# A twelve-stage decoder on one core: where the layer norms' pair sums are made, and how gamma and beta are applied

## The chip, the cores and the metric
One core of a Trainium2 chip runs the whole program in one launch. The metric is the device time of that core in microseconds: the median of three runs before the change is 2526.31 us (2524.64 to 2528.68).

## The reference
The input x is 8 sequences of 256 tokens with 256 channels, all in float32. Four layers of three sublayers each (self attention or a stand-in for it, cross attention on a 77-token context, and a mixture of experts) are applied as `x = x + f(_layernorm(x, axis=-1), ...)`, twelve in all. The norm is

```python
m = jnp.mean(x, axis=axis, keepdims=True)
v = jnp.var(x, axis=axis, keepdims=True)
return (x - m) / jnp.sqrt(v + eps)
```

Two expert sublayers, those of layers 1 and 3, end in a second norm of their own output, with weights: `(out - mu) / jnp.sqrt(var + eps) * gamma + beta`. So there are 14 norms, 12 without weights and 2 with them.

## The kernel before
Activations lie with channels on the partitions: `x` and `xn` are 128 partitions by KT = 2 channel tiles by 2048 tokens. A norm works on NCH = 4 chunks of CH = 512 tokens, and a chunk of both channel tiles is 1024 elements a partition. Every stage is one block of five instruction streams (TensorE, VectorE, ScalarE, GpSimd, and SyncE for DMAs), each in its own written order, joined by counting semaphores; blocks are divided by a barrier. Eleven stages run the class `Norm` at the head of their block. The first stage and the two weighted norms run the function `layernorm` in a block of its own, where `affine` holds gamma and beta (DMAs from L204). `layernorm(..., affine=...)` reads `xn` and adds its result to `x` (`dst`).

A norm has these steps per chunk:
1. pair: the two channel tiles are added (L334 in `Norm`, L280 and L265 in `layernorm`). Chunks 0 and 1 are added on VectorE, chunks 2 and 3 on GpSimd.
2. mean: TensorE multiplies the pair by a matrix of 1/256 (L346, L233), two passes a chunk in the trace, and so sums over partitions into PSUM.
3. subtraction on VectorE (L398, L284), one operand in PSUM.
4. square on ScalarE (L380, L251), then the two tiles' squares are added on GpSimd (L390, L269).
5. variance on TensorE (L353, L216), eight passes a chunk, square root (`deviation`) on ScalarE (L374, L245), reciprocal on VectorE (L405, L291), and the scale is spread over the partitions by TensorE transposes (L360, L224).
6. product on VectorE (L414, L300). With weights: one tensor_scalar per channel tile for gamma and beta (L306), then the addition to `x` (L309).

The order on each engine matters. VectorE: two pairs, four subtractions, reciprocals 0 and 1, product 0, reciprocal 2, product 1, and so on. ScalarE: squares 0, 1, 2, deviation 0, square 3, deviations 1, 2, 3. TensorE: four means, then variance 0, variance 1, spread 0, variance 2, spread 1, variance 3, spreads 2 and 3. GpSimd: two pairs, in cross attention the memset of `v_sb` (L498) and in other stages smaller memsets, then the four sums of squares. In cross attention TensorE puts half of the key projection (L521) between the means and the variances. In the first stage SyncE issues DMAs that zero scratch arrays, and waits for them at the end of the block.

Of the kernel before, what the change touches and what calls it, by code (L numbers as in the profile page):

```python
# [17 lines left out]
KT = D // P  # L18
# [146 lines left out]
def layernorm(core, name, src, dst, affine=None, parts=None, preload=()):  # L165
# [10 lines left out]
    with Stage(core, name) as st:  # L176
# [7 lines left out]
        table = st.buf("sqrt_table", [P, 1])  # L184
        later_pair_done = st.count("later_pair_done")
        pair_done, pair_square_done = st.count("pair_done"), st.count("pair_square_done")
# [11 lines left out]
        with nc.Block() as block:  # L198
# [13 lines left out]
            def _(pe):  # L212
# [15 lines left out]
                for c in range(NCH):  # L228
                    if c < NCH // 2:
                        pe.wait_ge(pair_done.sem, pair_done.at(c + 1))  # L230
                    else:
                        pe.wait_ge(later_pair_done.sem, later_pair_done.at(c - NCH // 2 + 1))
                    nc.tensor.matmul(ps[:, MEAN + c, :], core.mean_w[:], pair[:, c, :],  # L233
                                     start=True, stop=True).then_inc(mean_done.sem, 1)
# [6 lines left out]
            @block.scalar  # L241
            def _(act):
                def deviation(c):
                    act.wait_ge(var_done.sem, var_done.at(c + 1))
                    nc.scalar.activation(std[:, c], ps[:, VAR + c, 0:CT], ACT.Sqrt,  # L245
                                         bias=core.eps[:, 0:1]).then_inc(std_done.sem, 1)

                nc.scalar.activation(table[:], core.eps[:], ACT.Sqrt)
                for c in range(NCH):
                    act.wait_ge(centre_done.sem, centre_done.at(c + 1))  # L250
                    nc.scalar.activation(square[:, c], centred[:, :, tokens(c)], ACT.Square).then_inc(square_done.sem, 1)  # L251
                    if c >= 2:
                        deviation(c - 2)
                deviation(NCH - 2)
                deviation(NCH - 1)
                if parts is not None:
                    for c in range(NCH):
                        act.wait_ge(normed.sem, normed.at(c + 1))
                        nc.scalar.activation(parts[0][:, :, tokens(c)], dst[:, :, tokens(c)],
                                             ACT.Copy).then_inc(split_high.sem, 1)  # L260

            @block.gpsimd
            def _(pool):
                for c in range(NCH // 2, NCH):
                    nc.gpsimd.tensor_tensor(pair[:, c], src[:, 0, tokens(c)], src[:, 1, tokens(c)],  # L265
                                            ALU.add).then_inc(later_pair_done.sem, 1)
                for c in range(NCH):
# [10 lines left out]
            def _(dve):  # L278
                for c in range(NCH // 2):
# [14 lines left out]
                for c in range(NCH):  # L294
# [4 lines left out]
                    scale = ps[:, MEAN + c:MEAN + c + 1, :].to_broadcast([P, KT, CH])  # L299
                    scaled = nc.vector.tensor_tensor(centred[:, :, tokens(c)], centred[:, :, tokens(c)], scale, ALU.mult)  # L300
                    if affine is None:
                        scaled.then_inc(normed.sem, 1)
                        continue
                    chain.link(dve, scaled)
                    for k in range(KT):
                        ins = nc.vector.tensor_scalar(centred[:, k, tokens(c)], centred[:, k, tokens(c)],  # L306
                                                      gb[:, 0, k:k + 1], gb[:, 1, k:k + 1], ALU.mult, ALU.add)
                    chain.link(dve, ins)
                    nc.vector.tensor_tensor(dst[:, :, tokens(c)], dst[:, :, tokens(c)], centred[:, :, tokens(c)],  # L309
                                            ALU.add).then_inc(normed.sem, 1)  # L310


class Norm:
    CT = CH // P

    def __init__(self, st, src, dst, square=None, pairs=None):
# [6 lines left out]
        self.table = st.buf("sqrt_table", [P, 1])  # L323
        self.pair_done, self.later_pair_done = st.count("pair_done"), st.count("later_pair_done")
        self.mean_done, self.centre_done = st.count("mean_done"), st.count("centre_done")
# [6 lines left out]

    def add_pair(self, engine, c):
        return engine.tensor_tensor(self.pair[:, c], self.src[:, 0, self.tokens(c)], self.src[:, 1, self.tokens(c)], ALU.add)  # L334

    def later_pairs(self, pool):
        for c in range(NCH // 2, NCH):
            self.add_pair(self.nc.gpsimd, c).then_inc(self.later_pair_done.sem, 1)

    def means(self, pe):  # L340
        for c in range(NCH):
            if c < NCH // 2:
                pe.wait_ge(self.pair_done.sem, self.pair_done.at(c + 1))
            else:
                pe.wait_ge(self.later_pair_done.sem, self.later_pair_done.at(c - NCH // 2 + 1))
            self.nc.tensor.matmul(self.core.psum[:, c, :], self.core.mean_w[:], self.pair[:, c, :],  # L346
                                  start=True, stop=True).then_inc(self.mean_done.sem, 1)
# [45 lines left out]
    def centre(self, dve):  # L393
        for c in range(NCH // 2):
            self.add_pair(self.nc.vector, c).then_inc(self.pair_done.sem, 1)
        for c in range(NCH):
            dve.wait_ge(self.mean_done.sem, self.mean_done.at(c + 1))
            self.nc.vector.tensor_tensor(self.dst[:, :, self.tokens(c)], self.src[:, :, self.tokens(c)],  # L398
# [19 lines left out]
def cross_attention(core, name, w, mask=None):  # L418
# [9 lines left out]
    with Stage(core, name) as st:  # L428
# [55 lines left out]
        with nc.Block() as block:  # L484
# [11 lines left out]
            def _(pool):  # L496
                norm.later_pairs(pool)
                nc.gpsimd.memset(v_sb[:], 0.0).then_inc(v_zeroed.sem, 1)  # L498
# [341 lines left out]
def self_attention(core, name, w):  # L840
# [8 lines left out]
    with Stage(core, name) as st:  # L849
# [49 lines left out]
        with nc.Block() as block:  # L899
# [10 lines left out]
            def _(pool):  # L910
                norm.later_pairs(pool)
                nc.gpsimd.memset(ones[:], 1.0).then_inc(ones_filled.sem, 1)
# [733 lines left out]
def linear_mixture(core, name, w):  # L1646
# [10 lines left out]
    with Stage(core, name) as st:  # L1657
# [29 lines left out]
        with nc.Block() as block:  # L1687
# [11 lines left out]
            def _(pool):  # L1699
                norm.later_pairs(pool)  # L1700
                norm.pair_squares(pool)
# [178 lines left out]
def spiking_mixture(core, name, w, best_first):  # L1880
# [10 lines left out]
    with Stage(core, name) as st:  # L1891
# [69 lines left out]
        with nc.Block() as block:  # L1961
# [11 lines left out]
            def _(pool):  # L1973
                norm.later_pairs(pool)
                norm.pair_squares(pool)
# [320 lines left out]
def routed_mixture(core, name, kind, w, route_tables, mode, select_bias=None, store=None):  # L2296
# [11 lines left out]
    with Stage(core, name) as st:  # L2308
# [97 lines left out]
        with nc.Block() as block:  # L2406
# [40 lines left out]
            def _(pool):  # L2447
# [12 lines left out]

                norm.later_pairs(pool)
                nc.gpsimd.memset(ones[:], 1.0).then_inc(ones_set.sem, 1)
# [497 lines left out]
def linear_attention(core, name, w):  # L2960
# [10 lines left out]
    with Stage(core, name) as st:  # L2971
# [56 lines left out]
        with nc.Block() as block:  # L3028
# [11 lines left out]
            def _(pool):  # L3040
                norm.later_pairs(pool)
                nc.gpsimd.memset(v[:], 1.0)
# [292 lines left out]
def memory_filter(core, name, w):  # L3335
# [9 lines left out]
    with Stage(core, name) as st:  # L3345
# [31 lines left out]
        with nc.Block() as block:  # L3377
# [20 lines left out]
            def _(pool):  # L3398
                norm.later_pairs(pool)
                nc.gpsimd.memset(p[:, :, :, 0:PAD], 0.0).then_inc(padded.sem, 1)  # L3400
# [257 lines left out]
```

## Time and profile before

| | |
|---|---|
| median of three runs | 2526.31 us |
| profiled execution, own time | 2527.89 us |
| its span, first to last instruction | 2526.0 us |
| mean granted TensorE clock | 0.922 |
| instructions | 45572 |
| DMA over the span | 284.85 MB, mean 113 GB/s |

The profile is one execution. Each engine's busy time counts its own instructions; an engine that waits for a semaphore is idle. TensorE has two rows, PE for matmuls and PEld for loading weights. A granted clock of 1.0 is 2.4 GHz and of 0.5 is 1.2 GHz. "x2" in a row of the timeline means that two instructions of one kind are merged; the bracket gives the idle time before the first and what ended it.

### The profile page before, as it was taken

Reading aid. Unit: us, or ns where it says so; the run is one execution under the profiler, and the core shown is the slowest. Engines: PE = TensorE matmul, PEld = TensorE weight load, DVE = VectorE, ACT = ScalarE, POOL = GpSimd, SP = SyncE. Lnnn points to the kernel's source line nnn. Section 1 sums busy time; section 2 is a strip of 40 time slices with the busy share of each in tenths; the row PEclk is TensorE's granted clock in tenths of the full one; section 3 lists DMA queues with packets and bytes.
Section 4 is the critical chain, followed back from the end, with each engine's and each line's share of the span. In section 5 each row is a group of like instructions: output and inputs, shape, how many; then the busy total and the mean of one; then the engine's idle time right before and its main releaser. Section 6 shows DMA issues by size and latency. Waiting matters only on the chain. (4 is left out here: it accounts for less than half of the span.)

```text
span 2526.0 us, 45572 instructions
## 1 busy us (share of the span) xinstructions
PE 2226.5 (88%) x18648; PEld 1629.1 (64%) x18648; DVE 1298.3 (51%) x1668; ACT 1009.4 (40%) x1791; POOL 560.2 (22%) x384
## 2 busy tenths in 40 slices
PE   5899988989887889978888699997899898799995
PEld 3566666667565663333465599996666665699993
DVE  3555536866684962238787422223677586311114
ACT  2566655630353544531165112111566564333331
POOL 1322311030332320011101222222344301222221
PEclk7899998989997989988998799997899998799996
DMA  6999970010000010006102566664000003455543
GB/s 214 319 327 324 334 221 18 1 35 1 26 2 20 2 51 1 1 0 137 33 2 106 184 218 220 217 220 164 3 2 2 18 1 139 149 176 182 188 150 106
DMA packets 209066, 284.85 MB, mean 113 GB/s; under 512 B 18496, under 2 KB 190160, under 8 KB 197216
## 3 DMA queue, kind: packets, MB, share of 16 engines
q1 hardware_dynamic: 201376, 261.48, 32.2%
q0 software_dynamic: 7488, 20.46, 2.4%
q8 instruction: 153, 2.51, 0.4%
q14 instruction: 49, 0.40, 0.1%
HBM read 201.56 MB, written 71.17 MB: 108 GB/s over the span
## 5 line engine op out<-in xcount | busy, mean ns | idle before, releaser
L2500 PE MATMUL psum<-L_ffn_tile_in,L_ffn_first 128*128 128x128 f32 x2964 | 346.7, 276 | 0.0
L2500 PEld LDWEIGHTS psum<-L_ffn_tile_in,L_ffn_first 128*128 128x128 f32 x2964 | 340.4, 193 | 0.1
L2546 PE MATMUL psum<-L_ffn_second,L_ffn_places 128*128 x1092 | 248.8, 379 | 1.2 <-DVE L_ffn_tile_out L2839 0.7
L2546 PEld LDWEIGHTS psum<-L_ffn_second,L_ffn_places 128*128 128x128 f32 x1092 | 201.5, 190 | 26.2 <-issue 2.0
L695 ACT COPY L_xattn_probsT<-psum 77x512 f32<-77x512 f32 x256 | 135.8, 581 | 96.2 <-PE psum L570 96.1
L2458 POOL DMA_INDIRECT L_ffn_out_rows<-L_ffn_tile_out,L_ffn_put_at x78 | 77.2, 989 | 427.9 <-ACT L_ffn_tile_out L2659 224.8
L2652 ACT ACTIVATE L_ffn_places<-psum,L_ffn_first 128x128 f32<-128x128 f32 x312 | 89.4, 370 | 191.9 <-PE psum L2500 191.9
L2839 DVE TENSOR_SCALAR L_ffn_tile_out<-psum,L_ffn_slot 128x256 f32<-128x256 f32 x39 | 18.9, 484 | 248.6 <-PE psum L2546 248.6
L570 PE MATMUL psum<-identity,L_xattn_probs 128*77 128x128 f32 x1024 | 138.4, 279 | 4.9 <-ACT L_xattn_probsT L695 4.9
L1344 POOL TENSOR_TENSOR L_attn_scores<-L_attn_scores,L_attn_max 128x1024 f32<-128x1024 f32 (+1 forms) x32 | 87.8, 2751 | 231.2 <-DVE L_attn_max L1609 231.2
L570 PEld LDWEIGHTS psum<-identity,L_xattn_probs 128*77 128x77 f32 x1024 | 115.0, 148 | 24.5 <-issue 15.8
L2814 DVE TENSOR_SCALAR L_ffn_rows_in<-L_ffn_rows_in,L_ffn_slot 128x256 f32<-128x256 f32 x39 | 13.8, 353 | 212.1 <-DMA L_ffn_rows_in<-L_ffn_token_rows,L_ffn_take_at 211.9
L920 POOL TENSOR_TENSOR L_attn_scores<-L_attn_scores,L_attn_max 128x1024 f32<-128x1024 f32 (+1 forms) x32 | 87.4, 2751 | 121.1 <-DVE L_attn_max L1135 121.1
L1605 DVE TENSOR_TENSOR L_attn_scores<-psum,L_attn_scores 128x1024 f32<-128x1024 f32 (+1 forms) x32 | 56.3, 1758 | 94.2 <-DMA L_attn_scores<-rel_scores 63.1
L753 DVE TENSOR_REDUCE L_xattn_max<-psum 128x16 f32<-128x1232 f32 x48 | 69.1, 1439 | 56.9 <-PE psum L556 56.0
L581 PE MATMUL psum<-L_xattn_probsT,L_xattn_v 77*32 77x256 f32 x1024 | 82.1, 392 | 14.4 <-DVE L_xattn_y L787 13.8
L767 DVE TENSOR_REDUCE L_xattn_sums<-L_xattn_probs 128x16 f32<-128x1232 f32 x64 | 91.2, 1428 | 4.4 <-ACT L_xattn_probs L688 4.4
L334 POOL TENSOR_TENSOR attn_channel_tiles_added<-x_residual 128x512 f32<-128x512 f32 x14 | 21.7, 1569 | 315.7 <-POOLq L1687 105.9
L688 ACT ACTIVATE L_xattn_probs<-L_xattn_scores 128x1232 f32<-128x1232 f32 x64 | 79.0, 1234 | 28.2 <-DVE L_xattn_scores L760 23.3
L2639 ACT ACTIVATE L_ffn_act_out<-psum 128x512 f32<-128x512 f32 x39 | 23.3, 598 | 164.5 <-PE psum L2500 164.5
L1567 ACT COPY _attn_probs_by_distanceT<-psum 128x512 f32<-128x512 f32 x96 | 56.3, 586 | 80.0 <-PE psum L1414 79.5
L2452 POOL DMA_INDIRECT L_ffn_rows_in<-L_ffn_token_rows,L_ffn_take_at x78 | 76.0, 974 | 34.2 <-issue 23.2
(446 smaller groups left out, 4576.7 us busy)
## 6 DMA issues: line engine op xcount, KB each, us to landing
L_ffn_first<-in_L_ffn_first SPq DMA_DIRECT2D x39, 1408.0 KB, 6.1
L_ffn_first<-in_L_ffn_first SPq DMA_DIRECT2D x39, 1028.0 KB, 4.8
rel_scores<-L_attn_by_distance SPq DMA_DIRECT2D x16, 1024.0 KB, 9.5
L_attn_scores<-rel_scores SPq DMA_DIRECT2D x16, 1024.0 KB, 7.6
rel_probs<-L_attn_probs SPq DMA_DIRECT2D x16, 1024.0 KB, 8.6
L_attn_probs_by_distance<-rel_probs SPq DMA_DIRECT2D x16, 1024.0 KB, 7.4
L_attn_lagged<-L_attn_projected SPq DMA_DIRECT2D x64, 140.0 KB, 3.2
rel_scores<-L_attn_by_distance SPq DMA_DIRECT2D x16, 512.0 KB, 8.5
```

The costliest lines, as they stand in the source:

```text
L570: mm = nc.tensor.transpose(ps[0:SC, T_BANK + a, o:o + P], src, core.ident[:])
L581: mm = nc.tensor.matmul(ps[j * ROWS:(j + 1) * ROWS, Y_BANK, blk * S:(blk + 1) * S], lhs, pT[:, quad % 2, j, :], start=(c == 0), stop=(c == ...
L688: nc.scalar.activation(p_sb[:, g % 2, :], s_sb[:, g % 2, :], ACT.Exp).then_inc(exped.sem, 1)
L695: nc.scalar.copy(pT[:, quad % 2, 2 * a:2 * a + 2, :].rearrange("p j s -> p (j s)"), ps[0:SC, T_BANK + a, :]).then_inc(turned.sem, 1)
L767: nc.vector.tensor_reduce(sums[:, blk * NJ:(blk + 1) * NJ].rearrange("p j t c -> p (j t c)"), p_sb[:, g % 2].rearrange("p (a s) -> p a s", ...
L920: nc.gpsimd.tensor_tensor(tile, tile, top[:, u % SLOTS, :].rearrange("p (h o) -> p h o", o=1) .to_broadcast([P, 2 * NJ, size(u) // (2 * NJ)]),
L1344: nc.gpsimd.tensor_tensor(tile, tile, top[:, u % SLOTS, :].rearrange("p (h o) -> p h o", o=1) .to_broadcast([P, 2 * NJ, size(u) // (2 * NJ)]),
L2452: nc.gpsimd.indirect_dma_start(rows_in[:, b, :], None, token_rows[:, :], bass.IndirectOffsetOnAxis(take_at[:, i:i + 1], 0)).then_inc(gathe ...
L2458: nc.gpsimd.indirect_dma_start(out_rows[:, :], bass.IndirectOffsetOnAxis(put_at[:, i:i + 1], 0), y_sb[:, i % 2, :], None).then_inc(scatter ...
L2500: mm = nc.tensor.matmul(ps[:, bank, o:o + P], first[:, i % W1_BUFS, src[k]:src[k] + P], xT[:, i % 2, k, :], start=(k == 0), stop=(k == KT ...
L2546: mm = nc.tensor.matmul(ps[:, Y_BANK, 0:D], h[:, i % 2, m, :], second[:, bass.ds(e * (MT * D) + m * D, D)], start=(m == 0), stop=(m == MT ...
L2652: nc.scalar.activation(h[:, i % 2, m, :], ps[:, base + m // 4, m % 4 * P:(m % 4 + 1) * P], ACT.Gelu, bias=first[:, i % W1_BUFS, bias:bias ...
```

## The change
All four pairs are added on VectorE: pairs 0 and 1 ahead, pair 2 ahead of subtraction 1, and pair 3 ahead of subtraction 2. GpSimd's two additions, their semaphore and the calls of `later_pairs` in seven stages' functions go. In the weighted norms ScalarE adds beta straight to `x`, chunk by chunk, each ahead of that chunk's square; VectorE applies gamma and the spread scale in one instruction per channel tile, then waits for beta and adds the result to `x`.

```diff
 @block.tensor, means
-                    if c < NCH // 2:
-                        pe.wait_ge(pair_done.sem, pair_done.at(c + 1))
-                    else:
-                        pe.wait_ge(later_pair_done.sem, later_pair_done.at(c - NCH // 2 + 1))
+                    pe.wait_ge(pair_done.sem, pair_done.at(c + 1))
 @block.scalar
+                def add_beta(c):
+                    act.wait_ge(loaded.sem, loaded.at(32))
+                    for k in range(KT):
+                        ins = nc.scalar.activation(dst[:, k, tokens(c)], dst[:, k, tokens(c)], ACT.Identity,
+                                                   bias=gb[:, 1, k:k + 1])
+                    ins.then_inc(shifted.sem, 1)
...
                 for c in range(NCH):
+                    if affine is not None:
+                        add_beta(c)
                     act.wait_ge(centre_done.sem, centre_done.at(c + 1))
 @block.gpsimd
-                for c in range(NCH // 2, NCH):
-                    nc.gpsimd.tensor_tensor(pair[:, c], src[:, 0, tokens(c)], src[:, 1, tokens(c)],
-                                            ALU.add).then_inc(later_pair_done.sem, 1)
 @block.vector
+                for c in range(NCH // 2):
+                    add_pair(c)
                 for c in range(NCH):
+                    if 1 <= c and c + 1 < NCH:
+                        add_pair(c + 1)
                     dve.wait_ge(mean_done.sem, mean_done.at(c + 1))
...
-                    chain.link(dve, scaled)
                     for k in range(KT):
-                        ins = nc.vector.tensor_scalar(centred[:, k, tokens(c)], centred[:, k, tokens(c)],
-                                                      gb[:, 0, k:k + 1], gb[:, 1, k:k + 1], ALU.mult, ALU.add)
+                        ins = nc.vector.scalar_tensor_tensor(out=centred[:, k, tokens(c)], in0=centred[:, k, tokens(c)],
+                                                             scalar=gb[:, 0, k:k + 1], in1=ps[:, MEAN + c, :],
+                                                             op0=ALU.mult, op1=ALU.mult)
                     chain.link(dve, ins)
+                    dve.wait_ge(shifted.sem, shifted.at(c + 1))
                     nc.vector.tensor_tensor(dst[:, :, tokens(c)], dst[:, :, tokens(c)], centred[:, :, tokens(c)],
                                             ALU.add).then_inc(normed.sem, 1)
```

The class `Norm` gets the same order in `centre` and the same single wait in `means`.

## Rows read from the trace of the kernel before

**Rows 1.** The page, busy us, share of the span, instructions.
```profile
PE 2226.5 (88%) x18648; PEld 1629.1 (64%) x18648; DVE 1298.3 (51%) x1668; ACT 1009.4 (40%) x1791; POOL 560.2 (22%) x384
```
**Rows 2.** Stretches: start to end, us, busy by engine, PE clock, DMA share, GB/s.
```profile
649.69:665.14 15.45, 13.36 (x59) 9.07 (x60) 12.27 (x14) 8.04 (x12) 8.69 (x8) 0.78 0.35 104
...
2122.45:2140.24 17.79, 15.02 (x56) 10.44 (x56) 12.58 (x14) 7.92 (x12) 8.28 (x7) 0.60 0.90 353
...
sum 251.20, PE 207.65 PEld 146.59 DVE 189.34 ACT 106.42 POOL 133.34; mean PE 14.83 PEld 10.47 DVE 13.52 ACT 7.60 POOL 9.52
```
**Rows 3.** Timeline by engine, norm at 2122.45: start, duration, instruction, [idle before].
```profile
2122.45 2.36 DVE L334 TENSOR_TENSOR L_ffn_tokens<-x_residual 128x512 f32<-128x512 f32 x2 [0.32 <-PEq L484]
2125.31 1.22 DVE L398 TENSOR_TENSOR x_normed<-x_residual,psum 128x1024 f32<-128x1024 f32 x1 [0.49 <-PE psum L346]
...
2128.72 2.35 DVE L398 TENSOR_TENSOR x_normed<-x_residual,psum 128x1024 f32<-128x1024 f32 x2 [0.49 <-PE psum L346]
2131.22 0.18 DVE L405 RECIPROCAL L_ffn_rstd<-L_ffn_std 128x4 f32<-128x4 f32 x1
...
2123.20 6.61 PE L346 MATMUL psum<-L_ffn_tokens,mean_weights 128*128 128x512 f32 x8 [1.98 <-DVE L_ffn_tokens L334]
...
2140.38 1.08 PE L2557 MATMUL psum<-x_normed,L_ffn_wg 128*32 128x512 f32 x4 [1.75 <-DVE x_normed L414]
...
2122.84 3.10 POOL L334 TENSOR_TENSOR L_ffn_tokens<-x_residual 128x512 f32<-128x512 f32 x2 [123.49 <-POOLq L484]
...
2127.70 1.27 POOL L390 TENSOR_TENSOR L_ffn_tokens<-L_ffn_lane_match 128x512 f32<-128x512 f32 x1 [1.61 <-ACT L_ffn_lane_match L380]
```
**Rows 4.** All instructions of L334: ns minimum, median, maximum, first and last start.
```profile
L334 DVE TENSOR_TENSOR attn_channel_tiles_added<-x_residual x14: 684/694/1755, 384.8 to 1987.8; 128x512 f32<-128x512 f32 x14
L334 POOL TENSOR_TENSOR attn_channel_tiles_added<-x_residual x14: 1263/1586/1723, 385.1 to 1989.0; 128x512 f32<-128x512 f32 x14
```
**Rows 5.** Timeline by engine, norm at 1243.95.
```profile
1246.24 4.78 DVE L398 TENSOR_TENSOR x_normed<-x_residual,psum 128x1024 f32<-128x1024 f32 x4
1252.79 0.18 DVE L405 RECIPROCAL L_xattn_rstd<-L_xattn_std 128x4 f32<-128x4 f32 x1 [1.78 <-ACT L_xattn_std L374]
...
1246.37 2.84 PE L346 MATMUL psum<-attn_channel_tiles_added,mean_weights 128*128 128x512 f32 x6 [0.54 <-DVE attn_channel_tiles_added L334]
```
**Rows 6.** Timeline by engine, norm at 925.50.
```profile
927.79 1.21 DVE L398 TENSOR_TENSOR x_normed<-x_residual,psum 128x1024 f32<-128x1024 f32 x1
930.03 1.22 DVE L398 TENSOR_TENSOR x_normed<-x_residual,psum 128x1024 f32<-128x1024 f32 x1 [1.04 <-PE psum L346]
...
927.92 4.36 PE L346 MATMUL psum<-_ffn_channel_tiles_added,mean_weights 128*128 128x512 f32 x6 [0.55 <-DVE _ffn_channel_tiles_added L334]
```
**Rows 7.** First norm's end: timeline, and SyncE's waits (total, times, longest us).
```profile
22.96 3.09 SPq L207 DMA_DIRECT2D rel_probs<-mask_and_zero  x2
...
24.86 2.35 DVE L300 TENSOR_TENSOR x_normed<-x_normed,psum 128x1024 f32<-128x1024 f32 x2 [0.48 <-PE psum L224]
...
SPq L198 <- DMA rel_probs<-mask_and_zero: 2.3, 1, 2.3
```
**Rows 8.** Timeline, weighted norm at 1113.97, VectorE's chunk 0 and the next.
```profile
1123.35 1.22 DVE L300 TENSOR_TENSOR L_ffn_out_centred<-L_ffn_out_centred,psum 128x1024 f32<-128x1024 f32 x1 [0.48 <-PE psum L224]
1124.61 1.00 DVE L306 TENSOR_SCALAR L_ffn_out_centred<-L_ffn_out_centred,L_ffn_out_gamma_beta 128x512 f32<-128x512 f32 x2
1125.65 1.23 DVE L309 TENSOR_TENSOR x_residual<-x_residual,L_ffn_out_centred 128x1024 f32<-128x1024 f32 x1
...
1126.88 1.19 DVE L300 TENSOR_TENSOR L_ffn_out_centred<-L_ffn_out_centred,psum 128x1024 f32<-128x1024 f32 x1
```
**Rows 9.** Groups by form (busy us, mean ns, idle before); landing of the gamma_beta DMAs.
```profile
L3495 DVE SCALAR_TENSOR_TENSOR x_residual<-psum,L_attn_b,x_residual 128x512 f32<-128x512 f32 x8 | 5.7, 749 | 5.5 <-PE psum L3430 5.5
L3464 ACT ACTIVATE L_attn_projected<-psum,L_attn_b 128x512 f32<-128x512 f32 x8 | 5.5, 690 | 11.3 <-PE psum L3442 11.3
DMA to landing us min/median/max: 1.7/1.8/2.1
```
**Rows 10.** Timeline of ScalarE, norm at 1137.60, first row and first Identity.
```profile
1137.58 0.20 ACT L377 ACTIVATE L_attn_sqrt_table<-ln_eps 128x1 f32<-128x1 f32 x1 [10.01 <-PEq L198]
...
1154.03 0.69 ACT L3464 ACTIVATE L_attn_projected<-psum,L_attn_b 128x512 f32<-128x512 f32 x1 [4.16 <-PE psum L3442]
```

More of the change, by code:

```diff
@@ L184, in layernorm @@
         table = st.buf("sqrt_table", [P, 1])
-        later_pair_done = st.count("later_pair_done")
+        shifted = st.count("beta_added")
         pair_done, pair_square_done = st.count("pair_done"), st.count("pair_square_done")
@@ L278, in _, with add_pair @@
             def _(dve):
-                for c in range(NCH // 2):
+                def add_pair(c):
                     nc.vector.tensor_tensor(pair[:, c], src[:, 0, tokens(c)], src[:, 1, tokens(c)],
                                             ALU.add).then_inc(pair_done.sem, 1)
+                for c in range(NCH // 2):
+                    add_pair(c)
                 for c in range(NCH):
+                    if 1 <= c and c + 1 < NCH:
+                        add_pair(c + 1)
                     dve.wait_ge(mean_done.sem, mean_done.at(c + 1))
@@ L299, in _ @@
                     scale = ps[:, MEAN + c:MEAN + c + 1, :].to_broadcast([P, KT, CH])
-                    scaled = nc.vector.tensor_tensor(centred[:, :, tokens(c)], centred[:, :, tokens(c)], scale, ALU.mult)
                     if affine is None:
-                        scaled.then_inc(normed.sem, 1)
+                        nc.vector.tensor_tensor(centred[:, :, tokens(c)], centred[:, :, tokens(c)], scale,
+                                                ALU.mult).then_inc(normed.sem, 1)
                         continue
-                    chain.link(dve, scaled)
                     for k in range(KT):
-                        ins = nc.vector.tensor_scalar(centred[:, k, tokens(c)], centred[:, k, tokens(c)],
-                                                      gb[:, 0, k:k + 1], gb[:, 1, k:k + 1], ALU.mult, ALU.add)
+                        ins = nc.vector.scalar_tensor_tensor(out=centred[:, k, tokens(c)], in0=centred[:, k, tokens(c)],
+                                                             scalar=gb[:, 0, k:k + 1], in1=ps[:, MEAN + c, :],
+                                                             op0=ALU.mult, op1=ALU.mult)
                     chain.link(dve, ins)
+                    dve.wait_ge(shifted.sem, shifted.at(c + 1))
                     nc.vector.tensor_tensor(dst[:, :, tokens(c)], dst[:, :, tokens(c)], centred[:, :, tokens(c)],
@@ L323, in __init__ @@
         self.table = st.buf("sqrt_table", [P, 1])
-        self.pair_done, self.later_pair_done = st.count("pair_done"), st.count("later_pair_done")
+        self.pair_done = st.count("pair_done")
         self.mean_done, self.centre_done = st.count("mean_done"), st.count("centre_done")
@@ L331, in tokens, with add_pair @@
         return slice(c * CH, (c + 1) * CH)
[L333 to L338, printed above, removed]
+    def add_pair(self, c):
+        self.nc.vector.tensor_tensor(self.pair[:, c], self.src[:, 0, self.tokens(c)], self.src[:, 1, self.tokens(c)],
+                                     ALU.add).then_inc(self.pair_done.sem, 1)
     def means(self, pe):
         for c in range(NCH):
[L342 to L345, printed above, removed]
+            pe.wait_ge(self.pair_done.sem, self.pair_done.at(c + 1))
             self.nc.tensor.matmul(self.core.psum[:, c, :], self.core.mean_w[:], self.pair[:, c, :],
@@ L394, in centre @@
         for c in range(NCH // 2):
-            self.add_pair(self.nc.vector, c).then_inc(self.pair_done.sem, 1)
+            self.add_pair(c)
         for c in range(NCH):
+            if 1 <= c and c + 1 < NCH:
+                self.add_pair(c + 1)
             dve.wait_ge(self.mean_done.sem, self.mean_done.at(c + 1))
@@ L496, in _ @@
             def _(pool):
-                norm.later_pairs(pool)
                 nc.gpsimd.memset(v_sb[:], 0.0).then_inc(v_zeroed.sem, 1)
@@ L910, in _ @@
             def _(pool):
-                norm.later_pairs(pool)
                 nc.gpsimd.memset(ones[:], 1.0).then_inc(ones_filled.sem, 1)
@@ L1699, in _ @@
             def _(pool):
-                norm.later_pairs(pool)
                 norm.pair_squares(pool)
@@ L1973, in _ @@
             def _(pool):
-                norm.later_pairs(pool)
                 norm.pair_squares(pool)
@@ L2459, in scatter @@
                                                  y_sb[:, i % 2, :], None).then_inc(scattered[i % 2].sem, 16)
-                norm.later_pairs(pool)
                 nc.gpsimd.memset(ones[:], 1.0).then_inc(ones_set.sem, 1)
@@ L3040, in _ @@
             def _(pool):
-                norm.later_pairs(pool)
                 nc.gpsimd.memset(v[:], 1.0)
@@ L3398, in _ @@
             def _(pool):
-                norm.later_pairs(pool)
                 nc.gpsimd.memset(p[:, :, :, 0:PAD], 0.0).then_inc(padded.sem, 1)
```

## The prediction, made blind
> **What bounds the kernel now.** First the page's busy times: PE 88%, VectorE 51%, ScalarE 40%, GpSimd 22% [rows 1]. Every stage is a program block with a barrier, so VectorE's half-empty average says nothing of a norm, which opens each of the twelve stages (two more follow an expert stage): there PE, VectorE and ScalarE take turns. The table by stretches gives 14 norms, 251.2 us in all, mean DVE 13.5 us and PE 14.8 us busy in each, and PE at a granted clock of 0.60 and 0.78 in the two shown [rows 2]. So a norm is a serial chain on the path, on a TensorE that is often at its lower level, 1.2 GHz. I therefore read its instructions in order of time, engine by engine.
>
> In the norm at 2122.45 [rows 3] all eight mean matmuls run without a gap, 6.61 us, about 0.85 us a piece (the lower level); the subtractions start 1.7 us apart, each 0.49 us after VectorE fell idle, and wait for PE. GpSimd's two additions overlap VectorE's second one. What that costs is in the line's own answer: VectorE's pair takes 684 ns at best and 1755 ns at worst, GpSimd's 1263 to 1723 [rows 4]. The collision costs VectorE 1.07 us, but here PE is still in mean 0 until 2.6 us after the start, and the second pair, done at 2.36, is not late. The norm at 1243.95 [rows 5] is the opposite: PE is at 2.4 GHz (2.84 us for six), VectorE runs four subtractions back to back (4.78 us) and bounds the means. The norm at 925.50 [rows 6] is mixed: two fast matmuls, a gap, six in 4.36 us.
>
> **The change, part by part.** Times below are from the start of a norm's first addition.
>
> *Pairs moved from GpSimd to VectorE.* VectorE gains two additions of 0.69 us per norm; its second one loses the 1.07 us collision. Per norm that is a wash in busy time, but not in order: pair 2 now stands behind subtraction 0 and pair 3 behind subtraction 1, while GpSimd had both by 3.5 us (2122.84 + 3.10). A new collision arises: GpSimd's first sum of squares runs 5.25 to 6.52 [rows 3], just where pair 3 falls.
>
> (1) Norms that start at the low level and have no gap: walk 2122.45. Pairs at 0 to 1.3; mean 0 is done as before, subtraction 0 at 2.86 to 4.08. Pair 2 4.0 to 4.7. Subtraction 1 at 4.6 (was 4.56). Mean 2 starts at 4.75 instead of 4.32. Pair 3 could start at 5.75 but GpSimd reads until 6.52; in the old collision VectorE's addition ended 0.55 us after GpSimd's (2.36 against 1.8), so pair 3 ends at 7.1. Subtraction 2 starts at 7.0 (was 6.27), mean 3 at 7.15 (was about 6.03), subtraction 3 at 8.26 if PE is at the high level (was 7.41). Square 2, deviation 0, reciprocal 0, and the scale chain follow at that distance: +0.85 us. Bounds: 0.4 (pair 2 alone, no collision) and 1.7 (mean 3 at 0.85 a piece too). Four such norms stand in the twelve non-weighted ones that count: 384.77, 1137.60, 1753.87, 2122.45: +3.4.
>
> The Trainium skill, page "SBUF — State Buffer", section "SBUF: two separate sides", says that this port pair is an exclusive lock held for the whole instruction by whoever starts first. The trace agrees (0.55 us after GpSimd's end). Were it instead a shared bandwidth, pair 3 would lose only its share of the overlap and the four norms would cost about 0.3 us less each.
>
> (2) The norm at 1243.95: VectorE's line was 2.36, then four subtractions to 7.06. New: it waits for mean 0 until 1.96 (was free to start at 2.29), subtraction 0 to 3.2, pair 2 to 3.8, subtraction 1 to 4.9, pair 3 waits for GpSimd's sum of squares 0 (about 4.35 + 1.27 = 5.6) and ends 6.15. Mean 3 starts at 6.2, where it started at 4.24 before. PE's first key projection (L521) stands behind it, then variance 0, on which reciprocal 0 waited 1.78 us [rows 5]. So all of it moves: +2.0 us. Bounds 0.7 (no collision, pair 3 early) and 2.8.
>
> (3) The mixed ones, walked on 925.50: subtraction 0 now starts at 1.96 instead of 2.29, subtraction 1 at 3.7 instead of 4.53, subtraction 3 at 7.3 instead of 7.1. Sum of squares 1 is earlier by 0.8 us, the reciprocals later by 0.2; PE's variance and spread queue stands between: +0.1 us. Bounds -0.5 and +1. Six norms (515.52, 649.69, 785.43, 925.50, 1366.12, 1987.19): +0.6.
>
> (4) The first norm: SP issues the zeroing DMAs of its block until 26.05 and then waits 2.3 us for them, to 28.35, while VectorE is done at 27.21 [rows 7]. A cover of about 1.1 us hides the 1 us of delay: 0. If the cover is short, +0.5.
>
> (5) GpSimd starts its memsets and squares 3.1 us earlier. Its first square sum waits for ScalarE in most norms: nothing, save in cross attention, where its memset had held it; there PE's L521 stands ahead anyway.
>
> *Weighted norms* (1113.97 and 2494.91). Removed per chunk: a 1.22 us product, two tensor_scalar of 1.00 together; kept: the 1.23 us addition [rows 8]. Added: two scalar_tensor_tensor with a PSUM operand; the nearest row is L3495 at 749 ns [rows 9], so 1.42 for two that overlap by 0.08. One chunk, 3.50 us from 1123.35 to 1126.88, becomes about 2.75: -3.0 us per norm over four chunks. Bounds 0.55 a piece (tensor_scalar) and 0.75.
> Against it: ScalarE gets eight additions of beta. L3464, Identity with bias over 512, takes 690 ns [rows 9] (from PSUM; SBUF-to-SBUF not shown): 1.25 us for a chunk. Gamma and beta land 1.8 us after issue [rows 9], at about 2.2 to 2.5, so the first runs 2.6 to 3.85. They stand ahead of each square in ScalarE's queue, and deviations stand behind squares: square 2 ends at 9.15, deviation 0 at 9.4 (was 7.35), beta 3 to 10.55, square 3 to 11.55, deviation 1 at 11.75. VectorE asks for reciprocals 0 and 1 before its first product; that one started at 9.38 and now starts at 12.0: +2.6. Net -0.4 for 1113.97; the same walk from the slow start gives 12.4 instead of 10.0, net -0.6. Together -1.0. Bounds: -3 (beta at 0.5 us, hidden) and +3 (products no faster). No table load comes with Identity: in the stage at 1137.6 Sqrt and L3464 run with none between [rows 10]; were it otherwise, 1.28 us would be paid at each of eight changes in a norm.
>
> *TensorE's clock.* In all three walks PE now has gaps ahead of means 2 and 3. The rows show what was there when the level rose: means without a gap. The norm at 0.78 lasts 15.45 us, the one at 0.60 17.79 [rows 2], 2.3 us more. Three norms (649.69, 1137.60, 1243.95) run mostly at the high level, and I take it that one of them loses these 2.3 us. Bounds: -2 (a later grant speeds the variances instead) and +6.9.
>
> **The sum.** 3.4 + 2.0 + 0.6 + 0 - 1.0 + 2.3 = +7.3 us. The profiled execution took 2527.89 us (span 2526.05), 1.6 above the median of the three timed runs, so the median should be 2526.3 + 7.3 = 2533.6 us. What follows a norm waits for its last product (L2557, 1.75 us idle [rows 3]) or in PE's queue, so a norm's delay is the stage's.
>
> **The rivals.**
> A, nothing to be seen (25%): PE's variance and spread queue absorbs the late pairs as in (3), and the weighted norms give 2 to 3 us each. For it: reciprocals 1 to 3 wait for ScalarE and PE, not for subtractions. Against: reciprocal 0 starts 0.15 us after subtraction 3 in 2122.45. About +1: 2527.
> B, faster (20%): what the collision held is the path. In the mixed and fast norms mean 1 waited for the contended second pair (0.55 us of idle PE in 925.50). If seven norms gain 0.5 us and pair 3 slips in ahead of GpSimd, and the weighted ones 3 us each: -9.5, about 2517.
> C, clock lost widely (15%): a gap ahead of means 2 and 3 keeps PE low in all three fast norms and through L521 in the others: 5 + 6.9 + 3 = +15, about 2541. It decides from the point where the mean matmuls last over 7 us from first to last.
> D, it does less than it says: if ScalarE's beta lands late or VectorE waits for it in every chunk, the weighted norms are slower by 3 us each: 2540. Its chance is inside the 40% of mine, which with C makes slower 55%.
> The forecast itself has 40%. Range 2518 to 2545, with the likeliest case's own 2529 to 2540. A difference of 0.2% (5 us) is about what this measurement tells from none: faster 0.20, same 0.25, slower 0.55.
>
> **What would show it.** VectorE's second addition at 0.69 us in all norms. Pair 3 at 0.69 alone or up to 1.3 behind GpSimd; subtraction 3 at 8.3 in 2122.45's norm and near 7.3 in 925.50's. Mean 3 two microseconds later in 1243.95's. In the weighted ones a first product about 2.6 us later and a chunk of 2.75 us. The sum of the fourteen norms near 258 us, and nothing changed between them. I am wrong if the norms' sum is at or below 251 us, or if it grows and the time doesn't.

## The result and the profile after

The changed kernel is slower: 2543.31 us (median of 20 runs) against 2527.36 us for the kernel before (20 runs); the ratio is 1.0058, interval 1.0045 to 1.0072, or 11 to 18 us. The profiled execution took 2544.45 us (span 2542.6), 16.6 us over that of the kernel before. The forecast was 2533.6 us in a range of 2518 to 2545: the direction and the range held, but the growth forecast (7.3 us) was half of what was measured (15).

The page's busy times of the changed kernel, which answer to [rows 1]:

```profile
PE 2233.1 (88%) x18648; PEld 1630.3 (64%) x18648; DVE 1304.9 (51%) x1688; ACT 1016.4 (40%) x1807; POOL 517.7 (20%) x356
```

GpSimd lost 28 instructions and 42.5 us, VectorE gained only 6.6 us for 20 more instructions. By busy time nothing speaks against the change. The stretches of the norms do (start to end, us, busy by engine, PE clock, DMA share, GB/s), as [rows 2] for the kernel before:

```profile
656.12:676.52 20.40, 18.02 (x59) 12.79 (x60) 13.36 (x16) 8.10 (x12) 5.66 (x6) 0.58 0.26 79
...
1126.46:1148.58 22.12, 13.88 (x56) 10.49 (x56) 18.94 (x24) 11.07 (x18) 5.08 (x4) 0.69 0.01 0
1148.90:1167.38 18.48, 16.99 (x59) 11.39 (x60) 13.33 (x17) 5.24 (x9) 9.14 (x7) 0.59 0.14 35
1257.40:1274.76 17.36, 14.21 (x68) 10.27 (x69) 13.13 (x16) 7.72 (x15) 7.74 (x5) 0.90 0.17 46
1380.21:1400.94 20.73, 16.51 (x56) 12.02 (x56) 13.37 (x16) 8.10 (x12) 5.29 (x5) 0.59 0.82 319
...
2140.35:2157.35 17.00, 12.98 (x56) 8.65 (x56) 13.23 (x16) 7.99 (x12) 5.28 (x5) 0.74 0.89 351
...
sum 262.18, PE 209.40 PEld 145.56 DVE 196.43 ACT 115.79 POOL 91.40; mean PE 14.96 PEld 10.40 DVE 14.03 ACT 8.27 POOL 6.53
```

The fourteen norms take 262.2 us where they took 251.2. Three of them, at 656.12, 1148.90 and 1380.21, lasted 15.45, 15.36 and 16.91 us before: 11.9 us for these three alone, each now at a granted clock of 0.58 or 0.59. The two weighted ones fell by 1.2 and 1.3 us. In this pair of profiles the norms' 11.0 us are two thirds of the 16.6; with a second profile of each kernel, further down, they are 12.7.

The timeline of the norm at 656.12 (start, duration, instruction, idle before) shows how it comes about. These rows stand against the walk of [rows 3]:

```profile
661.85 1.34 DVE L343 TENSOR_TENSOR attn_channel_tiles_added<-x_residual 128x512 f32<-128x512 f32 x1
663.11 1.21 DVE L403 TENSOR_TENSOR x_normed<-x_residual,psum 128x1024 f32<-128x1024 f32 x1
665.03 1.22 DVE L403 TENSOR_TENSOR x_normed<-x_residual,psum 128x1024 f32<-128x1024 f32 x1 [0.71 <-PE psum L349]
...
660.85 1.12 PE L349 MATMUL psum<-attn_channel_tiles_added,mean_weights 128*128 128x512 f32 x2 [0.37 <-DVE attn_channel_tiles_added L343]
663.24 1.75 PE L349 MATMUL psum<-attn_channel_tiles_added,mean_weights 128*128 128x512 f32 x2 [1.26 <-DVE attn_channel_tiles_added L343]
...
661.37 1.27 POOL L393 TENSOR_TENSOR attn_channel_tiles_added<-L_attn_square 128x512 f32<-128x512 f32 x1 [4.34 <-ACT L_attn_square L383]
```

Pair 3 (661.85) meets GpSimd's first sum of squares and takes 1.34 us. TensorE waits 0.37 us for pair 2 and then 1.26 us for pair 3. The stretches of the same norm, cut at that wait, show the granted clock, in the column behind the busy times:

```profile
656.87:661.98 5.11, 4.74 (x6) 1.46 (x6) 3.55 (x5) 1.77 (x4) 0.77 (x3) 0.67 0.75 235
661.98:663.24 1.26, 0.00 (x0) 0.00 (x0) 1.26 (x2) 1.04 (x1) 0.80 (x2) 1.00 0.54 160
663.24:668.20 4.96, 4.96 (x19) 4.05 (x20) 2.48 (x3) 2.27 (x3) 2.79 (x3) 0.54 0.15 42
668.20:676.52 8.32, 8.32 (x35) 7.28 (x36) 5.33 (x7) 2.27 (x5) 0.88 (x1) 0.50 0.00 0
```

TensorE holds the high level (2.4 GHz) through mean 2 (1.12 us for two matmuls) and through the whole wait, in which it has nothing to do, and loses it within mean 3 (1.75 us for two, 0.54 over that stretch). The variances and spreads that fill the rest of the norm run at 1.2 GHz. In the kernel before most of the same matmuls had it; the stretches of its norm at 649.69:

```profile
650.44:656.14 5.70, 5.47 (x11) 2.20 (x11) 4.66 (x4) 2.42 (x4) 4.55 (x5) 0.70 0.73 221
656.14:659.05 2.91, 1.80 (x16) 1.75 (x17) 1.74 (x3) 2.58 (x4) 2.44 (x2) 1.00 0.40 114
659.05:665.14 6.09, 6.09 (x36) 5.12 (x35) 5.12 (x7) 2.29 (x5) 1.29 (x2) 0.72 0.01 3
```

A norm of the kernel before can lose the level too, and without any gap between its means: in a second execution of that kernel (below) the norm at 655.89 lasted 18.09 us at 0.59, with its eight mean matmuls in one piece (timeline):

```profile
656.63 6.02 PE L346 MATMUL psum<-attn_channel_tiles_added,mean_weights 128*128 128x512 f32 x8 [2.33 <-DVE attn_channel_tiles_added L334]
```

So a gap is not needed for the loss. Whether it makes the loss more frequent, or dearer, one trace can't tell; that is left to the experiments.

In the norm at 1257.40, which starts at the high level and keeps it long (0.90), the gaps are there too, 1.06 and 1.27 us, and the key projection follows them (against [rows 5]):

```profile
1261.19 1.13 PE L349 MATMUL psum<-attn_channel_tiles_added,mean_weights 128*128 128x512 f32 x2 [1.06 <-DVE attn_channel_tiles_added L343]
1263.58 1.12 PE L349 MATMUL psum<-attn_channel_tiles_added,mean_weights 128*128 128x512 f32 x2 [1.27 <-DVE attn_channel_tiles_added L343]
1264.55 2.24 PE L525 MATMUL psum<-context,L_xattn_wk 128*128 128x308 f32 x8
```

The timeline of the weighted norm at 1126.46 on ScalarE and VectorE, to be read beside [rows 8, 9]:

```profile
1128.85 1.33 ACT L243 ACTIVATE x_residual<-x_residual,L_ffn_out_gamma_beta 128x512 f32<-128x512 f32 x2 [0.93 <-DMA L_ffn_out_gamma_beta<-in_L_ffn_ln_b]
...
1138.07 1.39 DVE L313 SCALAR_TENSOR_TENSOR L_ffn_out_centred<-L_ffn_out_centred,L_ffn_out_gamma_beta,psum 128x512 f32<-128x512 f32 x2
1139.50 1.22 DVE L318 TENSOR_TENSOR x_residual<-x_residual,L_ffn_out_centred 128x1024 f32<-128x1024 f32 x1
1140.64 0.17 DVE L299 RECIPROCAL L_ffn_out_rstd<-L_ffn_out_std 128x4 f32<-128x4 f32 x1
1140.73 1.38 DVE L313 SCALAR_TENSOR_TENSOR L_ffn_out_centred<-L_ffn_out_centred,L_ffn_out_gamma_beta,psum 128x512 f32<-128x512 f32 x2
```

Its two new instructions among the groups by line, both weighted norms together (busy us, mean ns, idle before):

```profile
L313 DVE SCALAR_TENSOR_TENSOR L_ffn_out_centred<-L_ffn_out_centred,L_ffn_out_gamma_beta,psum 128x512 f32<-128x512 f32 x16 | 11.1, 734 | 0.0
L243 ACT ACTIVATE x_residual<-x_residual,L_ffn_out_gamma_beta 128x512 f32<-128x512 f32 x16 | 10.6, 709 | 1.7 <-DMA L_ffn_out_gamma_beta<-in_L_ffn_ln_b 0.9 <-DMA L_ffn_out_gamma_beta<-in_L_ffn_beta 0.8
```

A chunk takes 2.66 us (1138.07 to 1140.73) and not 3.50, but the first product starts 11.6 us after the norm's start and not at 9.4. Pair 3 collides here as well, and longer than anywhere else in this profile: it starts 0.03 us after GpSimd's sum (1131.21, 1.26 us long), takes 1.78 us, and again ends 0.55 us after it (timeline):

```profile
1131.24 1.78 DVE L283 TENSOR_TENSOR _out_channel_tiles_added<-x_normed 128x512 f32<-128x512 f32 x1
```

### The profile page after: what moved, and what is told of

It is laid out like the page before. It is cut to its first block and busy times, and to the rows that moved or that the text cites. A ratio compares the mean times of both kernels' runs of the same rounds, so it can differ in the third digit from the quotient of the medians.

```text
span 2542.6 us, 45590 instructions
## 1 busy us (share of the span) xinstructions
PE 2233.1 (88%) x18648; PEld 1630.3 (64%) x18648; DVE 1304.9 (51%) x1688; ACT 1016.4 (40%) x1807; POOL 517.7 (20%) x356
## 5 line engine op out<-in xcount | busy, mean ns | idle before, releaser
L692 ACT ACTIVATE L_xattn_probs<-L_xattn_scores 128x1232 f32<-128x1232 f32 x64 | 78.8, 1232 | 28.2 <-DVE L_xattn_scores L764 23.3
L2639 ACT ACTIVATE L_ffn_act_out<-psum 128x512 f32<-128x512 f32 x39 | 23.3, 597 | 165.0 <-PE psum L2500 165.0
L1131 DVE TENSOR_TENSOR L_attn_scores<-psum,L_attn_bias 128x1024 f32<-128x1024 f32 (+1 forms) x32 | 56.2, 1756 | 50.9 <-PE psum L951 50.8
```

The source lines that it names most:

```text
L692: nc.scalar.activation(p_sb[:, g % 2, :], s_sb[:, g % 2, :], ACT.Exp).then_inc(exped.sem, 1)
```

## The experiments

Theory 1: the loss is where pairs 2 and 3 stand. Behind the subtractions they are late, pair 3 also collides, and TensorE's gaps cost it the high clock. The rivals: the added work on VectorE, or on ScalarE in the weighted norms, costs wherever it stands. Ratios are to the kernel before, run on the same chip; brackets give 95% intervals. That kernel's median was 2517.6 us on the chip of the two halves, of the first run of all four ahead and of the filled gaps; 2525.7 on that of the second run of all four ahead, of three ahead, of the collision taken away and of the kernel before again; 2525.1 on that of both at once and of the change again. The change itself (1.0058) was not timed in these sets, save for the single run of its second profile, so a comparison with it is one of ratios.

**Each half alone.** The first takes the whole pair part and leaves the weighted norms as they were:

```diff
-                        add_beta(c)
...
+                    scaled = nc.vector.tensor_tensor(centred[...], centred[...], scale, ALU.mult)
+                    chain.link(dve, scaled)
-                        ins = nc.vector.scalar_tensor_tensor(...)
+                        ins = nc.vector.tensor_scalar(...)
```

> The pair additions as changed, the weighted norms as before. Theory 1 (late pairs 2 and 3 leave TensorE with gaps, and with them its high clock): the norms' sum is 265 us against 251, and the time 17 us over the kernel before, 2.5 more than the full change, since the two weighted norms (22.1 and 22.6 us in the changed kernel, 23.3 and 23.9 before) were its only gain. Rival (the weighted norms' added ScalarE work is the loss): within 3 us of the kernel before.

Measured: 1.0077 (1.0049 to 1.0105, from six runs), 2539.88 against 2517.62 us; norms' sum 267.0 us. The second takes only the weighted part, in the kernel before:

```diff
 kernel before
+                    if affine is not None:
+                        add_beta(c)
...
-                        ins = nc.vector.tensor_scalar(...)
+                        ins = nc.vector.scalar_tensor_tensor(...)
+                    dve.wait_ge(shifted.sem, shifted.at(c + 1))
```

> Pairs 2 and 3 on GpSimd as before, the weighted norms as changed. Theory 1: the other twelve norms are as before, 251 us in all less 2 to 3 us; the time 2 to 4 us under the kernel before (0.1%). Rival (added ScalarE work is the loss): over 10 us slower.

Measured: 1.0000 (0.9987 to 1.0013). The weighted norms take 22.1 and 22.6 us in its profile against 23.3 and 23.9 before, so the gain of 2.5 us is in the trace, but it is smaller than the interval of 3 us to either side, and the 2 to 4 us that I expected did not show in the time. The loss is the pairs'. The added ScalarE work is ruled out as its cause.

**The same work in another order.** All four pairs on VectorE, ahead of subtraction 0:

```diff
-                for c in range(NCH // 2):
+                for c in range(NCH):
                     add_pair(c)
                 for c in range(NCH):
-                    if 1 <= c and c + 1 < NCH:
-                        add_pair(c + 1)
```

> The changed kernel with all four pairs on VectorE ahead of subtraction 0. VectorE does the same work as in the change; only the order differs. Theory 1 (order): the means run without a gap, no addition meets GpSimd's sums of squares, norms that start at the low clock are as before (subtraction 0 waits for mean 0 until 2.86 us anyway, four additions end at 2.5), norms that start high lose 0.2 us; norms' sum 247 to 252 us, time 0 to 5 us under the kernel before. Rival (load: two more additions on VectorE cost wherever they stand, 1.4 us in each of 13 norms): 10 to 18 us over the kernel before, as the change.

Measured: 0.9969 (0.9952 to 0.9986), 2511.39 against 2517.62 us. VectorE does what it does in the change, and the kernel is faster than before, by somewhat more than the 0 to 5 us expected. That is the verdict on the load rival. A second time, on another chip:

> All four pairs ahead, once more, beside the kernel with three ahead. 0.2 to 0.4% under the kernel before if the first result holds on another chip; the rival that it was that chip's chance gives 0.

Measured: 0.9958 (0.9944 to 0.9973), 2514.66 against 2525.73 us. In its trace, the instructions of the pair line, those of one kind of stage in one row (ns minimum, median, maximum, then from when to when):

```profile
L341 DVE TENSOR_TENSOR attn_channel_tiles_added<-x_residual x28: 683/686/694, 388.5 to 1982.3; 128x512 f32<-128x512 f32 x28
```

The timeline of its norm at 1243.99:

```profile
1243.99 2.50 DVE L341 TENSOR_TENSOR attn_channel_tiles_added<-x_residual 128x512 f32<-128x512 f32 x4 [0.32 <-PEq L3372]
1246.40 4.61 DVE L399 TENSOR_TENSOR x_normed<-x_residual,psum 128x1024 f32<-128x1024 f32 x4
...
1244.74 3.70 PE L347 MATMUL psum<-attn_channel_tiles_added,mean_weights 128*128 128x512 f32 x8 [1.85 <-DVE attn_channel_tiles_added L341]
1248.27 2.24 PE L521 MATMUL psum<-context,L_xattn_wk 128*128 128x308 f32 x8
```

And the sum over its fourteen norms, from the table by stretches:

```profile
sum 236.60, PE 196.05 PEld 142.86 DVE 185.86 ACT 116.06 POOL 90.69; mean PE 14.00 PEld 10.20 DVE 13.28 ACT 8.29 POOL 6.48
```

No addition takes over 694 ns, so neither the old collision on pair 1 [rows 4] nor the new one on pair 3 is left; the eight mean matmuls run in one piece of 3.70 us; the key projection starts 4.3 us after the norm's start, where it started at 5.1 before and at 7.15 in the change. The norms take 236.6 us (239.3 in the first run of it), 13 us under the kernel before, of which the time shows 6 to 11.

This gain has more than one source. The weighted norms, changed here too, give 2.5 of the 13 us. And GpSimd, free of its two additions, starts its memset 3.1 us earlier, which in the kernel before stood ahead of the sums of squares in cross attention. GpSimd in the norm at 1243.95 of the kernel before, then at 1243.99 here (timelines):

```profile
1247.39 2.65 POOL L498 MEMSET L_xattn_v<- 77x3072 f32 x1
1250.01 5.04 POOL L390 TENSOR_TENSOR attn_channel_tiles_added<-L_xattn_square 128x512 f32<-128x512 f32 x4
...
1248.79 5.10 POOL L391 TENSOR_TENSOR attn_channel_tiles_added<-L_xattn_square 128x512 f32<-128x512 f32 x4 [1.84 <-ACT L_xattn_square L381]
```

The first sum starts right behind the memset, 6.06 us after the norm's start, before, and here 4.80 us after it, when its square arrives. By the tables of stretches the four cross-attention norms give 6.8 us (69.4 as the mean of two profiles, 62.7 here), half of all. How much is the old collision's end and how much the earlier memset, no run shows: none takes GpSimd's additions away and leaves VectorE's order as it was.

**Three ahead, one between.**

```diff
+                for c in range(NCH - 1):
                     add_pair(c)
                 for c in range(NCH):
+                    if c == 1:
+                        add_pair(NCH - 1)
```

> The changed kernel with pairs 0, 1 and 2 on VectorE ahead of subtraction 0 and pair 3 between subtractions 0 and 1. Pair 3 then ends at 3.7 us in a norm that starts high and at 4.7 in one that starts low, before mean 3 is due (3.8 and 6.0) and before GpSimd's first sum of squares (4.3 and 5.25), so without a collision. If only lateness and collision matter, it is as fast as all four ahead (0.3% under the kernel before), and norms that start high start subtraction 0 at 1.9 and not 2.4: up to 0.3 us less in each. If any addition between subtractions costs, it lies between all four ahead and the change.

Measured: 0.9982 (0.9967 to 0.9998); norms' sum 242.1 us. It is faster than before but, beside all four ahead on the same chip (0.9958), not as fast, as it should be if only lateness and collision matter. The two intervals just overlap, and one of its norms (1136.14, 17.8 us at 0.60) lost the clock where that of all ahead (1137.65, 15.3 us at 0.72) did not. Whether a free addition between subtractions costs by itself stays open.

**The collision taken away.** GpSimd waits for pair 3 before its first sum of squares:

```diff
     def pair_squares(self, pool):
+        pool.wait_ge(self.pair_done.sem, self.pair_done.at(NCH))
         for c in range(NCH):
```

> The changed kernel, but GpSimd waits for pair 3 ahead of its first sum of squares, so that pair 3 takes 0.69 us and not 1.34 and GpSimd's sum starts up to 1.2 us later. If the collision is a large part of the loss (0.65 us later mean 3 in 13 norms, and a longer gap on TensorE): 5 to 9 us faster than the change, 0.2 to 0.4% over the kernel before. If the order is the loss with or without it: 0.5 to 0.6% over before, as the change.

Measured: 1.0022 (1.0007 to 1.0036), norms' sum 250.8 us: 9 us of the change's 15 are gone (4 to 14 by the two intervals). TensorE's wait for pair 3 falls from 1.27 to 0.61 us in the norm at 1246.87, here with pair 3 ahead of it (timeline):

```profile
1251.64 0.69 DVE L344 TENSOR_TENSOR attn_channel_tiles_added<-x_residual 128x512 f32<-128x512 f32 x1
...
1252.38 1.13 PE L350 MATMUL psum<-attn_channel_tiles_added,mean_weights 128*128 128x512 f32 x2 [0.61 <-DVE attn_channel_tiles_added L344]
```

**The gaps filled.** Late pairs and collision stay; TensorE gets something to do:

```diff
+            if c in (1, 2):
+                n = P * c
+                self.nc.tensor.matmul(self.core.psum[:, 7, 0:n], self.core.mean_w[:], self.pair[:, 0, 0:n],
+                                      start=True, stop=True)
```

> The changed kernel with two matmuls more on TensorE in each of the eleven norms of the class: 128 columns behind mean 1 and 256 behind mean 2, into an unused bank, so that its gaps ahead of means 2 and 3 are mostly filled. Late pairs and the collision stay. Theory 1 with the clock as the large part: the high level comes before mean 3 as in the kernel before, the long norms (20.4, 18.5 and 20.7 us in the changed one) fall by 2 to 4 us, time 5 to 9 us over the kernel before instead of 15. Rival (the delay of the pairs itself, not the clock): no gain over the change, 15 us over before, or 2 more for the filler.

Measured: 1.0030 (1.0015 to 1.0046). Matmuls that compute nothing of use make the changed kernel 7 us faster (2 to 12 by the two intervals). The granted clock over the whole program was 0.925 to 0.934 in these 12 runs, against 0.914 to 0.925 in the 20 of the change and 0.919 to 0.927 in the kernel before beside it: with the gaps filled, TensorE has the high level for more of the time. The three long norms of the change last 16.35, 16.51 and 16.01 us in this profile, which is of the fastest of the 12 runs (2517.0 us; their median is 2527.0). In its norm at 643.08 (timeline) they leave 0.43 us of the wait for pair 3, and mean 3 runs at the high level, 1.12 us for two where the change needed 1.75:

```profile
646.71 0.63 PE L353 MATMUL psum<-attn_channel_tiles_added,mean_weights 128*128 128x128 f32 x2
...
648.49 0.59 PE L353 MATMUL psum<-attn_channel_tiles_added,mean_weights 128*128 128x256 f32 x2
649.51 1.12 PE L349 MATMUL psum<-attn_channel_tiles_added,mean_weights 128*128 128x512 f32 x2 [0.43 <-DVE attn_channel_tiles_added L343]
```

**Both at once**, to see whether these are two losses or one:

> The changed kernel with both: TensorE's two small matmuls in the gaps, and GpSimd waiting for pair 3 ahead of its first sum of squares. Pairs 2 and 3 still stand behind subtractions. If clock and collision are two separate losses of about 7 and 9 us, as the single tests gave, their sum is more than the whole loss of 15 and the kernel comes out at or under the kernel before (0 to -0.1%). If they are one loss, because a collision's delay is also what opens the gap, the two tests overlap: 0.1 to 0.2% over before.

Measured: 1.0019 (1.0005 to 1.0033), 5 us over the kernel before. Together they recover 10 us, hardly more than the collision's 9 alone, where two separate losses would give 16. That speaks for an overlap, the collision costing in part by opening the gap in which the clock is lost. But it is not shown: the ratios for separate losses add up to 0.9994, and the four intervals together allow 0.003 to either side of it, which reaches the measured 1.0019. What the 5 us that are left consist of (late pairs, the rest of the gap, GpSimd's later start) stays open too.

**Two profiles of one kernel.** The kernel before again:

> The kernel before, for a second profile of it. If what follows a norm is constant but for DMA and the granted clock, the same thirteen stretches between norms come out within 3 us each, and norms that start high (649.69, 1137.60, 1243.95) vary by 1 to 3 us with the clock even in the same kernel.

Three rows of its table of the norms, columns as above:

```profile
655.89:673.98 18.09, 16.66 (x59) 11.91 (x60) 12.66 (x14) 8.02 (x12) 8.71 (x8) 0.59 0.31 89
...
1376.29:1391.42 15.13, 12.33 (x56) 7.75 (x56) 12.46 (x14) 8.02 (x12) 8.29 (x7) 0.73 0.88 335
...
sum 249.84, PE 205.61 PEld 144.38 DVE 189.53 ACT 106.63 POOL 133.21; mean PE 14.69 PEld 10.31 DVE 13.54 ACT 7.62 POOL 9.52
```

Measured: 2531.19 us in one run. The same norm takes 15.45 us at 0.78 in one execution and 18.09 at 0.59 in the other. The other two that I named, 1137.60 and 1243.95, repeat within 0.1 us; instead those at 1366.12 and 2122.45 went from 16.91 to 15.13 and from 17.79 to 15.61. What follows the norms, the stretch after the first left out, adds up to 1905.7 and 1909.5 us. The change again:

> The changed kernel once more, for a second profile. The walk's fixed marks (subtraction 3's start, pair 3's end) come out within 0.1 us where the level at the start is the same; which norms lose the high level differs from the first profile, but two to four of the twelve last over 19 us.

The same table of this execution:

```profile
11.53:32.09 20.56, 16.53 (x56) 11.86 (x56) 13.36 (x16) 6.62 (x10) 5.09 (x4) 0.68 0.71 210
...
659.81:680.20 20.39, 18.02 (x59) 12.80 (x60) 13.36 (x16) 8.10 (x12) 5.66 (x6) 0.58 0.27 79
...
1383.99:1400.20 16.21, 13.10 (x56) 7.57 (x56) 13.23 (x16) 7.99 (x12) 5.29 (x5) 0.71 0.89 340
...
sum 264.28, PE 214.92 PEld 149.53 DVE 195.53 ACT 115.71 POOL 91.88; mean PE 15.35 PEld 10.68 DVE 13.97 ACT 8.26 POOL 6.56
```

Measured: 2547.37 us in one run. The marks of the walk repeat. Over 19 us, weighted norms aside, last the first norm and the one at 659.81; those at 1152.73 and 1773.58 take 18.5 at 0.59. The "two to four" that I expected are just two, and only if the first norm counts. The norm at 1383.99 (20.7 us in the first profile) kept its clock. By the means of two profiles each, the norms grew by 12.7 us (250.5 to 263.2), of the 14.7 that the timed runs show. What follows them, counted as above, takes 1908.1 and 1910.3 us in the change, on average 1.6 more than in the kernel before, where two executions differ by 3.8; the stretch behind the first norm takes 2.3 more.

## Why the prediction was right and where it was not

*The walk.* Subtraction 3 was put at 8.26 us in a slow start; in the norm at 1148.90 it starts at 8.28 (timeline):

```profile
1157.18 1.22 DVE L403 TENSOR_TENSOR x_normed<-x_residual,psum 128x1024 f32<-128x1024 f32 x1
```

In the norm that was walked, 2140.35 here, it starts at 7.84, as its means ran faster than assumed, and where the level was lost, at 656.12, only at 8.91. In 925.50's place it was put near 7.3 and starts at 7.33. Pair 3 was to end at 7.1; it ends at 7.07 (661.85 plus 1.34, less 656.12). Mean 3 of the fast norm was put at 6.2; it starts at 6.18. GpSimd's sum ends at 662.64 and pair 3, 684 ns long where it meets nothing, at 663.19, 0.55 us later, while GpSimd's sum took 1.27 us, as long as one that meets no addition. The Trainium skill ("SBUF — State Buffer", section "SBUF: two separate sides") calls this an exclusive lock and not a split of bandwidth; the trace agrees here too. As delays, the 0.85 us put on each slow start were too much: by the means of two profiles the three that did not lose more of the clock (384.77, 1753.87, 2122.45) grew by 0.7, 0.2 and 0.6 us.

*The clock* is the step that failed, by its size: "I take it that one of them loses these 2.3 us". In the two profiles of the change it is lost six times in norms that held it in a profile of the kernel before: twice each at 656.12 and 1148.90, once each at 1380.21 (0.58 or 0.59 in all five) and in the first norm (0.68). In the two of the kernel before it is lost twice in this sense, at 655.89 (0.59) and at 2122.45 (0.60). By the means of two profiles, 656.12 grew by 3.6 us, 1148.90 by 3.1, 1380.21 by 2.5 and the first by 2.7, 12 of the 12.7 us in all; the walk alone had given these four 1.1. So the clock's term, put at 2.3, measured about 11 (12 less 1.1), over its bound of +6.9. Two things were missed. The cost is larger than the difference of two norms, since with the level lost in mean 3 all variances and all spreads run slow: 20.40 us at 0.58 against 15.45 at 0.78. And norms outside the three named can lose it too: 1366.12 was costed at +0.1, and the first norm, at 0.87 in the kernel before, at nothing. Rival C (+15 us, 2541) gives about the size that was measured. Of its three norms two lost the level and 1257.40 kept it, and its mark, means of over 7 us from first to last, parts these: 8.1 us at 656.12 and 7.5 at 1148.90, 6.5 at 1257.40. It does not hold beyond them: the norms at 797.77, 1771.32 and 2006.40 have means of 7.5 us too, and run at 0.84, 0.69 and 0.81. What decides between them stays open.

*The fast norm* was mis-sized the other way: +2.0 forecast, +0.9 measured. The key projection did start 2.0 us later (7.15 against 5.1), but the high level stayed for longer, 0.90 over the norm where it had been 0.84.

*The first norm*, costed at nothing under the wait for the zeroing DMAs. In the first profile that held: it ended at 27.60 for 27.21, and the next block began as before (28.73 there), by this row of the timeline:

```profile
28.64 0.38 SPq L1321 DMA_DIRECT2D L_attn_wq<-in_L_attn_wq  x1
```

In the second it lost the clock, ended at 32.09, and the next block began right behind; the timeline of that execution, to be read beside [rows 7]:

```profile
29.74 2.35 DVE L309 TENSOR_TENSOR x_normed<-x_normed,psum 128x1024 f32<-128x1024 f32 x2 [0.48 <-PE psum L224]
32.36 0.38 SPq L1321 DMA_DIRECT2D L_attn_wq<-in_L_attn_wq  x1
```

The cover of 1.1 us was right for the walk's delay and too short for a lost clock (28.73 became 32.36).

*The weighted norms*: -1.0 forecast, -2.5 in the traces. The order of the steps was right, and a chunk took 2.66 us for 2.75. The first product came at 11.6, not 12.0, as the steps ahead of it came earlier, square 2 ending at 9.0 for 9.15 and deviation 1 at 11.5 for 11.75. Beta's activation takes 709 ns from SBUF, near the 690 taken from PSUM [rows 9].

*The rivals.* B was wrong about the change. The mechanism it named, the old collision on pair 1 holding back mean 1, is in the traces (0.55 us of idle PE before, none with all four ahead), but how much of the 6 to 11 us gained there is its part was not isolated. A's absorption is seen in two norms: 925.50 went from 17.98 to 17.62 us, and 515.52 from 17.65 to 17.55.

## What to carry to other kernels

Work moved to an idle engine costs by its place in that engine's queue, not by its busy time: with the same two additions (and the same weighted norms) this kernel is 0.58% slower where they stand behind subtractions and 0.3 to 0.4% faster where they stand ahead. Walk the order of each queue, and wherever TensorE gets a new wait of a microsecond in a stage like this, price it twice: the delay itself, and, as a case with a chance of its own in every such stage, all later matmuls at the lower clock. When work goes from one of VectorE and GpSimd to the other, list every two-input addition that will then run beside a GpSimd read.

## What the runs showed of the hardware

The granted clock of one short stage differs between executions of one program, 15.45 us at 0.78 and 18.09 at 0.59, so one profile can't price it; two of each kernel were needed here. Filling TensorE's gaps with useless matmuls gained 7 us. How long a collision lasts depends on when the addition meets GpSimd's: at 656.12 it started 0.48 us into GpSimd's sum and took 1.34 us, at 1126.46 it started 0.03 us into it and took 1.78; both ended 0.55 us after it. With nothing to meet it takes 0.684 us.
